# Attention and quantised feed-forward on 8 cores: the transposing DMA of P moved from the queue of SP to that of ScalarE

## The diff under test

The transposing DMA and its two waits are taken out of SP's program and put into ScalarE's, behind the exponentials of the same tile. SP keeps the load of the residual rows (`r2b`) and the store of the output. In ScalarE's program the issue now stands ahead of the copy to `aqT` of tile i-2 and of the step of the second norm of tile i-3.

```diff
@@ sync_program
             for b in range(B):
                 for i in range(NST + 3):
                     if i < NST:
-
                         g = til(b, i)
-                        e.wait_ge(a_exp, g + 1)
-                        if g:
-                            e.wait_ge(mm_pv, 8 * g)
-                        e.dma_start_transpose(out=PT[:], in_=Pb[:]).then_inc(xp_p, 16)
                         if g:
                             e.wait_ge(v_at, 2 * g)
                         e.dma_start(out=r2b[:], in_=xt[rows(b, i), :]).then_inc(ld_res, 16)
@@ scalar_program, exps(b, i)
                 e.activation(out=Pb[:], in_=scor[:], func=AF.Exp, scale=INV32,
                              bias=st(s + 9), accum_out=st(s + 10)).then_inc(a_exp, 1)
 
+                e.wait_ge(a_exp, g + 1)
+                if g:
+                    e.wait_ge(mm_pv, 8 * g)
+                e.dma_start_transpose(out=PT[:], in_=Pb[:]).then_inc(xp_p, 16)
+
```

## The program it belongs to

```python
Q = x @ W1 + b1;  K = x @ W2 + b2;  V = x @ W3 + b3
attn = softmax(Q @ K.T / sqrt(1024))
x = layernorm(x + (attn @ V) @ W4 + b4)
# feed-forward with quantised operands
u = weight / w_scale                     # w_scale = mean|weight| + 1e-8
w_quant = clip(round(u), -1, 1)
a_scale = max|x| over a row + 1e-8
a_quant = round(clip(x / a_scale * 127, -128, 127))
y = (a_quant @ w_quant.T) * (w_scale * a_scale / 127)
x = layernorm(x + y)
```

## Baseline

| | |
|---|---|
| time, median of 3 runs | 2608.43 us (2608.43 to 2609.91) |
| profiled execution, its own time | 2608.63 us |
| span of the slowest core (2601.5 to 2607.1 over 8 cores) | 2607.1 us |
| PE busy | 2551.7 us (98%) |
| DVE busy | 1287.8 us (49%) |
| ACT busy | 549.0 us (21%) |
| chain that ended last, PE's share | 96% |
| issue of the transposing DMA on SP, min / median / max of 64 | 4.681 / 4.821 / 8.294 us |
| the same DMA, issue to landing, min / median / max | 6.7 / 7.3 / 10.4 us |

### Profiler output for the unedited kernel

The page is one execution under the profiler, slowest core; times in us unless marked ns, Lnnn a source line. Parts: engine busy times, 40 slices in busy tenths (PEclk is TensorE's granted clock), DMA queues, the critical chain, the costliest instruction groups (busy, mean ns, idle before and its releaser), DMA issues.

```text
span 2607.1 us, 34239 instructions; the slowest of 8 cores (2601.5 to 2607.1 us)
## 1 busy us (share of the span) xinstructions
PE 2551.7 (98%) x12692; PEld 1175.5 (45%) x12692; DVE 1287.8 (49%) x2695; ACT 549.0 (21%) x657; POOL 71.7 (3%) x126
## 2 busy tenths in 40 slices
PE   7999999999999999999989999999999999999996
PEld 3444444444444444444434444444444444444442
DVE  2213345555555555555542213555555555555554
ACT  0031122222222222222211122222222222222221
POOL 4000000000000000000010000000000000000000
PEclk9999999999999999999989999999999999999998
DMA  9952143323333333333584003233333333333321
GB/s 161 154 154 81 49 79 76 77 73 73 73 77 73 73 73 74 73 76 80 106 149 108 33 33 77 65 73 73 73 75 80 81 78 85 73 73 74 73 69 57
DMA packets 322354, 212.49 MB, mean 82 GB/s; under 512 B 269328, under 2 KB 287760, under 8 KB 321680
## 3 DMA queue, kind: packets, MB, share of 16 engines
q1 hardware_dynamic: 285936, 147.39, 24.6%
q0 software_dynamic: 27808, 46.15, 9.7%
q10 hardware_dynamic: 8448, 16.78, 1.7%
HBM read 113.82 MB, written 54.53 MB: 65 GB/s over the span
## 4 chain that ended last, share of the span: by engine, by line
PE 96%; DMA 1%; DVE 1%; ACT 1%; issue 0%; POOL 0%; DVEq 0%; ACTq 0%; SPq 0%; POOLq 0%
PE psO L328 34%; PE psS L319 33%; PE psS L283 8%; PE psS L296 8%; PE psO L350 8%; PE ps L268 2%; PE psT L338 1%; DMA VP<-w 1%; PE ps L305 0%; DMA PT<-Pb 0%; ACT Pb L718 0%; DVE scor L459 0%; POOL VP L165 0%; DVE x L513 0%; POOL VP L167 0%
## 5 line engine op out<-in xcount | busy, mean ns | idle before, releaser
L328 PE MATMUL psO<-VP,PT 128*128 128x512 bf16 x4096 | 899.0, 380 | 9.6 <-DMA PT<-Pb 5.1
L319 PE MATMUL psS<-XT,qtt 128*128 128x512 bf16 x4096 | 903.9, 379 | 2.4 <-DVE csb L453 1.2
L328 PEld LDWEIGHTS psO<-VP,PT 128*128 128x128 bf16 x4096 | 401.8, 98 | 496.7 <-issue 16.5
L319 PEld LDWEIGHTS psS<-XT,qtt 128*128 128x128 bf16 x4096 | 398.1, 98 | 472.0 <-issue 3.4
L459 DVE TENSOR_SCALAR_CACHE_REDUCE scor<-psS,csb 128x1024 f32<-128x1024 f32 x256 | 327.9, 1282 | 302.4 <-PE psS L319 282.2
L718 ACT ACTIVATE Pb<-scor,stats 128x4096 bf16<-128x4096 f32 x64 | 237.4, 3709 | 483.5 <-DVE stats L472 483.5
L546 DVE SCALAR_TENSOR_TENSOR attn<-psO,stats,r2b 128x512 f32<-128x512 f32 x128 | 96.1, 751 | 432.6 <-PE psO L328 432.6
L350 PE MATMUL psO<-wqT,aqT 128*128 128x512 fp8e4 x1024 | 232.9, 381 | 6.2 <-ACT aqT L726 6.2
L283 PE MATMUL psS<-W,XT 128*128 128x512 bf16 x1024 | 226.3, 382 | 3.2 <-DVE VP L441 3.1
L296 PE MATMUL psS<-XT,Mb 128*128 128x512 bf16 x1024 | 225.5, 381 | 1.2 <-ACT GT L689 1.2
L441 DVE TENSOR_TENSOR VP<-psS,b4b 128x512 bf16<-128x512 f32 x128 | 88.4, 692 | 247.5 <-PE psS L283 247.3
(11 more groups left out here) (77 smaller groups left out, 845.4 us busy)
## 6 DMA issues: line engine op xcount, KB each, us to landing
r2b<-xt SPq DMA_DIRECT2D x64, 512.0 KB, 4.9
out<-x SPq DMA_DIRECT2D x64, 512.0 KB, 4.9
XT<-xf POOLq DMA_DIRECT2D x16, 1024.0 KB, 51.2
gts<-GT ACTq DMA_DIRECT2D x16, 1024.0 KB, 4.4
qtt<-gts POOLq DMA_DIRECT2D x64, 256.0 KB, 2.9
x<-wt SPq DMA_DIRECT2D x16, 512.0 KB, 4.4
VP<-w3t POOLq DMA_DIRECT2D x16, 128.0 KB, 19.5
VP<-w POOLq DMA_DIRECT2D x8, 256.0 KB, 15.0
```

The lines of the kernel that those rows point to most:

```text
L319: mm = e.matmul(psS[:, j % 4, :], qtt[:, i % 2, c, :], XT[:, c, j * TBW:(j + 1) * TBW], start=(c == 0), stop=(c == 7))
L328: mm = e.matmul(psO[:, h, :], PT[:, t, :], VP[:, t, h * TBW:(h + 1) * TBW], start=(t == 0), stop=(t == LAST), skip_group_check=True)
```

## Expected

TensorE, busy 98% of the span, was taken to bound the kernel; steady tiles lose nothing, the sequence ends lose 4.6 and 1.6 us, sum 6.2 us, giving 2614.6 us, range 2608.5 to 2627.

## On the chip

Change in run time: +5.8%.

The kernel became slower: 2763.01 us (median) against 2608.55 us, a ratio of 1.058 with a 95% interval of 1.0556 to 1.0605. The forecast was 2614.6 us, with a range up to 2627. One of the four runs was slow, with a lower granted clock on one die; the median counts it and the ratio leaves it out.

The account below looks back on a forecast made before the run.

Parts of the forecast that it names:

- the issue's length, 4.83 us: Steady tile: the transposing DMA's issue would hold ScalarE 4.83 us, moving the copy to aqT from 1827.89 to about 1832.4.
- about 0.5 us of slack: Steady tile: feed-forward could start at 1833.7, TensorE comes to it at 1834.27, so a steady tile loses nothing.
- 8.29 us: End of first sequence: the issue takes 8.29 us, moving the feed-forward by 8 us.
- about 60 us for each microsecond beyond it: All tiles: each microsecond of ScalarE issue beyond 5.3 us costs about 60 us.
- slow matmuls change places and not grow in number: Ends of sequences: matmuls that run slowly after a pause would change places, not number.
- the case that the forecast left outside its range: Much slower than the forecast, which would need an issue over 5.3 us on ScalarE; range ended at 2627 us.
- The sum of 6.2 us: Ends of the two sequences together: 6.2 us lost, 4.6 in the first and 1.6 in the second.
- lost 1.6 us, as forecast: End of second sequence: feed-forward moves 4.5 us, PV starts at 2564.2 instead of 2562.57, 1.6 us lost.
- not 4.6: End of first sequence: PV of tile 31 moves from 1307.81 to about 1312.4, 4.6 us lost.

## Review

### Why the prediction was wrong

**The main cause.** The transposing DMA's issue grew from 4.82 to 7.56 us, because SP, no longer held by that issue, sent the 512 KB load of the residual rows out 0.85 us after it began. The load's packets then ran among its own: in the 2.5 us from 3.0 us after the start of an issue, 700 packets of the transposing DMA got through instead of 2125. ScalarE was held for that time, its copy to `aqT` came later, and TensorE waited for the copy in 60 of 64 tiles: 134.5 us against 6.2 us. Busy time of TensorE rose by another 32.3 us, 25.6 us of it in the feed-forward matmuls behind those waits (258.5 against 232.9 us). With the load held back until the transposed P had landed, and everything else as changed, the issue took 4.85 us and the kernel 2616.73 us, 0.3% above before instead of 5.8%.

**The step that failed.** The forecast took the issue's length, 4.83 us, over to ScalarE as a constant and left "about 0.5 us of slack" in a steady tile. The slack was there, and larger than that: in a tile of the run with a quarter of the load an issue of 6.08 us left TensorE waiting for 0.35 us, and in the changed kernel one of 7.57 us for 1.83 us; both put its end at an issue of about 5.7 us, 0.9 us above 4.83. The length was wrong. It had been measured while the issuer's own order kept the next load back, and the change took this order away. The forecast asked what waits behind the issue on ScalarE and not what SP would now do earlier.

**The mark that was there.** One issue of the kernel before took 8.29 us. It stood at the end of the first sequence, where the software queue loads the next sequence's operands; so the trace gave a sign, from one tile, that this issue grows when other transfers run. The forecast used the 8.29 us as a price of that place alone.

**The price per microsecond.** The forecast said that an issue over 5.3 us would cost about 60 us for each microsecond beyond it. With 7.56 us that makes 2.26 x 60 = 136 us, near the 152.4 us by which the span grew, but two errors cancel in it: the waits began only at 5.7 us (1.92 us a wait at the median, with longer ones above it), and the slow matmuls behind the waits, 25.6 us, were not in the price. For the ends of the sequences the forecast had slow matmuls change places and not grow in number, and in the steady tiles it had none; in the changed kernel 16 of 64 feed-forwards ran slowly, one before. That the price comes near is luck. The way in which the delay reaches TensorE was right; the case that the forecast left outside its range was the one that came.

**The ends of the sequences.** The sum of 6.2 us was for them. With the load held back, they are what is left: 2616.73 - 2609.54 = 7.2 us, interval 0.15 to 0.45% (4 to 12 us). On the core from which the forecast was read, the end of the second sequence lost 1.6 us, as forecast: the wait ahead of the feed-forward grew by 4.4 us and the one ahead of PV shrank by 2.9. The end of the first lost 2.0 us and not 4.6, because the issue there took 5.67 us and not 8.29; on the slowest core it took 9.31 us, and 6.3 us were lost. So the reasoning on the ends holds, but the length of that one issue differs from core to core, and that the sum is so near is in part luck.

**Not ScalarE.** With the transposing DMA on SP and the residual load on ScalarE, again 0.85 us apart, SP's issue took 7.90 us on the core on which ScalarE's took 7.56. Moving the transposing DMA back to SP does not shorten the issue; keeping the load away does. The Trainium skill says in "DMA: Bandwidth & Descriptors", section "Issuing engines are not separate DMA queues", that DMAs run on the same 16 engines and interleave, whoever issued them. The trace of the changed kernel agrees: in one stretch of 2.5 us, 118 packets from SP's queue and 700 from ScalarE's ran side by side. The same section calls the time to initiate a DMA usually small beside the DMA; here it was 4.82 of 7.3 us, so for this DMA the measurement says otherwise.

**What is open.** A load sent out 0.85 us after the issue's start has its packets among those of the transposing DMA from about 3 us on; one sent out 1.2 us after has none there in the same stretch (1863 packets of the transposing DMA in a tile of the changed kernel, none of the load), nor has one sent out 2.85 us after (1983 and none). The issues took 4.6 to 5.3 us in the one case and 4.8 to 5.0 us (medians) in the other. Why 0.35 us make this difference was not settled. Nor was the step from the packets to the issue: that the added time goes with the load's bytes (0.6 us for 128 KB, 2.7 us for 512 KB) fits an issuer that is held while the load's packets keep its own from moving, but no run shows what the issuer waits for.

### What to carry to other kernels

Work that leaves a queue sets free what stood behind it: ask of each such transfer when it will now start and what it will run beside. The issue time of a long transposing DMA was not a property of the engine here; it held for the traffic it was measured in, and the longest issue of the trace before is a hint of what other traffic may do to it. Issue such a DMA from an engine that owes TensorE nothing; if it must stand ahead of urgent work, hold the neighbouring loads back by a semaphore.

### What the runs showed of the hardware

Medians are over the 64 issues of a core, ranges over the cores. The issue of one 128 x 4096 bf16 transposing DMA held SP or ScalarE for 4.8 to 5.0 us with no load sent out in its first 0.9 us, 5.4 us with 128 KB sent out at 0.85 us, and with 512 KB 6.8 to 7.6 us (ScalarE) and 7.2 to 8.1 us (SP). A load of 512 KB that was sent out 2.85 us in left the issue at 4.8 to 5.0 us, and moved only the landing, from 6.7 to 8.9 us. Three tiles with the load 1.2 us in had issues of 4.6 to 5.3 us. At the end of the first sequence, with the next sequence's loads under way on the software queue as well as the residual load, single issues took 14.26 us (on ScalarE) and 20.02 us (on SP).
